# A six-stage decoder kernel: FFN halves in two PSUM banks, products in halves, norms without a negated mean, new orders

## The chip, the cores and the metric

The kernel runs on the eight NeuronCores of one Trainium2 chip. Each core computes its own 512 rows of the 4096, with no traffic between the cores. The metric is the device time of the slowest core, in us. Five engines work on a core: TensorE (PE in the profile, PEld its loading of weights), VectorE (DVE), ScalarE (ACT), GpSimd (POOL) and SyncE (SP, which here only issues DMAs). Each executes its own list of instructions in order and waits on semaphores.

## What is computed

Two decoder layers, with a residual and a layer norm behind each of six parts:

```python
x = _layernorm(x + attention_with_alibi(x))          # 16 heads of 16, 64 rows a sequence
x = _layernorm(x + attention_over_context(x, ctx))   # one head of 256
x = _layernorm(x + int8_ffn(x))                      # 256 -> 1024 -> 256, rows rounded to +-127
x = _layernorm(x + fourier_attention(x))             # per-head FFT, normed, cumulated, inverse
x = _layernorm(x + int8_cross_attention(x, ctx, mask))
x = _layernorm(x + experts(x))                       # 8 experts, best 2, and a shared one
```

The FFN rounds twice: the rows of x, and the rows of gelu(...), each to integers by the row's largest value. The norm is

```python
(x - mean(x)) / sqrt(var(x) + eps)
```

## The kernel before

A core has four tiles of 128 rows, and the six parts are stages through which each tile goes: ALIBI, WIDE, FFN, FOURIER, CROSS and EXPERTS (with ROUTING). The weights stay in SBUF. Work is software-pipelined over tiles and stages: while one tile is in FFN, the next is in WIDE and the one before it in FOURIER. The order is written out by hand: the table `DUE` gives each step of each stage, on each engine, a number per tile, and `schedule` (L300) sorts an engine's steps by these numbers. They do nothing but sort. Every engine then runs its list in order, so a step that waits holds up all that stands behind it on its engine.

Steps that the change touches, with their lines in the kernel before:

- Norms. `norm_vector` computes sums and moments on VectorE (L327, L330) and the negated mean (L333). `norm_rstd` takes the root on GpSimd (L345, L347), and `norm_apply` (L355), also on GpSimd, adds the negated mean and multiplies.
- Preparation. Four Fourier products fold DFT matrices into weights. The first two (L581) multiply the query and the key-value weights by the DFT matrix: two row chunks and two halves of the inner sum each, of 256 columns. The matrix is zero outside each head, and its columns are ordered by frequency and then by head.
- Expert weights. They come in 32 slices (L651). ScalarE scales a slice to a 16-bit high part (L656) and then in place (L657); GpSimd subtracts for the low part (L662). SP may load slice i only when the low part of slice i - 3 is done.
- Heads (ALIBI and CROSS). Queries and keys (L802), scores (L760), biased scores and row maxima (L936, L942), shift on GpSimd (L1027), exponentials (L919), transposes of probabilities (L815), ScalarE's copy (L906), and the products with the values (L859) in one step of 32 after both halves of the probabilities are copied.
- FFN. Rows are rounded (L1267), multiplied by the first weights (L1323), scaled (L1276), gelu (L1363), row maximum (L1280), rounding on GpSimd (L1234). Then four transposes of 128 columns into PSUM bank 2 (L1307, step `turned_0`), ScalarE's copy (L1348), four more transposes into the same bank (`turned_1`), a second copy, and eight products in bank 3 (L1340, `projected`), which VectorE scales and adds to the residual (L1295).
- Experts. A unit's gate and up products are six matmuls in one step (L1621); then the activation (L1657), a product on VectorE (L1684), transposes (L1633) and the down product (L1648).

The core of the FFN's TensorE steps:

```python
def half_turned(half):
    e.wait_ge(s.h_rounded, u + 1)
    if past(2 * u + half):
        e.wait_ge(s.ht_out, 2 * u + half)      # the copy before has left bank 2
    ...
if part == "projected":
    e.wait_ge(s.ht_out, 2 * (u + 1))           # both copies
    if past(u):
        e.wait_ge(ln.sum, count(ph, u - 1))    # VectorE has read the tile before
```

Of the kernel before, what the change touches and what calls it, by code (L numbers as in the profile page):

```python
# [72 lines left out]
def landed(u, n=1):  # L73
# [9 lines left out]
        (ALIBI, "load"): (1.1, 3.9, 5.7, 18.2),  # L83
        (WIDE, "load"): (32.9, 38.5, 42.5, 50.7),
        (CROSS, "load"): (46.1, 47.4, 73.2, 99.1),
        (EXPERTS, "store"): (190.7, 206.2, 213.7, 215.3),
        ("prepare", "values_out"): (2,),
        ("prepare", "rows"): (6.1,),
        ("prepare", "four"): (4.3,),
        ("prepare", "late"): (45.2,),  # L90
        ("prepare", "c0"): (25.2,),
        ("prepare", "ffn"): (17.7,),
        ("split", "load"): (3, 3.4, 4.8, 5.2, 17.3, 21.7, 24.8, 32.4, 38.1, 42.1, 44.3, 44.8, 47, 50.3, 54.7,
            61, 63.5, 66, 72.7, 74.1, 78.9, 87.3, 88.2, 89.1, 95.6, 98.7, 103.3, 113.5, 136.2, 137.1, 142.2,
            143.1),
        ("prepare", "small"): (2.5,),
# [12 lines left out]
        (WIDE, "rstd"): (58.4, 63.4, 70, 79.7),
        (FFN, "rows"): (65.9, 67.1, 78.9, 83.1),  # L110
        (FFN, "round"): (68.6, 76.9, 81.4, 89.7),
        (FFN, "rstd"): (75.3, 84.7, 90.8, 96.9),
        (FOURIER, "cross"): (89.1, 99.3, 105.5, 113.5),
        (FOURIER, "rstd"): (93, 103.3, 110.3, 120.3),
        (CROSS, "rows"): (96.2, 111.9, 134.5, 152),
        (CROSS, "shift"): (104.5, 106.5, 117.2, 118.6, 128, 129, 144.3, 145.5),
        (CROSS, "sum"): (119.6, 130, 148.4, 168.1),
        (CROSS, "rstd"): (121.1, 133, 151.1, 172.4),
        (ROUTING, "exp"): (125.9, 139.5, 161, 180.8),
        (EXPERTS, "rstd"): (168.8, 189.3, 203.4, 213.7),  # L120
        ("split", "low"): (16.3, 20.8, 23.8, 31.4, 37.1, 41.1, 42, 42.9, 43.8, 49.3, 53.7, 60, 62.5, 65, 71.8,
            72.7, 78, 86.3, 87.2, 88.1, 94.6, 97.7, 102.3, 112.6, 135.2, 136.1, 141.2, 142.2, 149.1, 150, 152.7,
            155.9),
    },
    "scalar": {
        (ALIBI, "keys"): (8.6, 14.6, 24.4, 36.2),
        (ALIBI, "values"): (10.6, 19, 31.3, 46.5),
        (ALIBI, "exp"): (16.4, 22.2, 25.4, 32, 35.6, 39.9, 42.3, 46),
        (ALIBI, "probs"): (21.7, 24.9, 33.4, 34.8, 40.5, 43.6, 48.7, 53.5),
        (ALIBI, "turned"): (29.4, 42.8, 48.2, 57),  # L130
        (WIDE, "x_turned"): (39.7, 49.2, 55.8, 64.2),
        (WIDE, "queries"): (43.3, 52.4, 58.5, 67.2),
        (WIDE, "exp"): (48, 54.7, 62.1, 74),
        (WIDE, "values"): (49.6, 55, 63.4, 74.9),
        (WIDE, "probs"): (49.5, 58.7, 63.2, 74.7),
        (FFN, "x_turned"): (63, 67.6, 74.2, 83.5),
        (FFN, "gelu"): (65.9, 71.1, 77, 86.3),
        (FFN, "turned_0"): (70.6, 79.1, 83.9, 91.7),
        (FFN, "turned_1"): (72.1, 81.6, 85.4, 93.1),
        (FOURIER, "x_turned"): (78, 87.4, 93.6, 99.8),  # L140
        (FOURIER, "square"): (80.6, 89.9, 97, 106.1),
        (FOURIER, "turned"): (88.2, 98.3, 103.9, 112.2),
        (CROSS, "turned"): (96.8, 108.7, 117.1, 127.4, 145.6, 166.5),
        (CROSS, "keys"): (100.1, 112.5, 121.9, 134.5),
        (CROSS, "values"): (107.1, 116.3, 128.4, 152.6),
        (CROSS, "exp"): (105.6, 107.9, 118.5, 119.6, 130.5, 131, 148.6, 149.6),
        (CROSS, "probs"): (109.1, 110, 120.2, 121.5, 131.9, 132.4, 155.7, 156.4),
        (ROUTING, "x_high"): (123.6, 136.6, 158.7, 177.9),
        (EXPERTS, "silu"): (127, 127.9, 134.3, 135.7, 136.4, 138.7, 139.8, 141.1, 142, 144, 146.7, 146.9, 152.4,
            153.4, 154.6, 156.2, 157.2, 161.4, 162.3, 163.6, 164.5, 165.8, 168.5, 169.4, 170.7, 173.3, 174.6,  # L150
            175.5, 177.7, 178.8, 181.2, 182.1, 183.9, 184.8, 186.1, 187, 188.4, 190.6, 191.5, 194.1, 195, 197.5,
            198.9, 199.8, 202.5, 203.8, 204.7, 206.1),
        (EXPERTS, "h_high"): (141.3, 145.1, 149.1, 153.6, 156.9, 162.7, 166, 169.8, 172.4, 174.4, 182.5, 185.2,
            190.8, 194.3, 196.5, 200, 202.9, 205.2, 207.8, 210.6),
        ("prepare", "fourier"): (29.9, 36.7, 37.1, 38.5),
        ("prepare", "ffn_round"): (50.4, 51.4, 56, 59.8),
        ("prepare", "heads_turned"): (40.9, 45.5),
        ("prepare", "heads_scales"): (44.1,),
        ("split", "high"): (11.3, 16.9, 22.7, 30.4, 32.6, 33.9, 37.6, 38.8, 41.4, 44.6, 52.6, 57.5, 58.9, 60.7,
            67.8, 68.7, 69.6, 78.3, 79.6, 82, 92.2, 93.8, 101.3, 102.2, 113.7, 117.6, 123.9, 124.7, 144.2,  # L160
            145.9, 150.1, 154.8),
    },
    "vector": {
        (ALIBI, "keys"): (7.7, 13.7, 23.5, 34.8),
        (ALIBI, "biased"): (11.9, 12.5, 17.2, 18.4, 28.1, 31.5, 38.6, 39.9),
        (ALIBI, "largest"): (14.5, 17.8, 19, 19.6, 28.8, 32.9, 39.3, 42.9),
        (ALIBI, "inverse"): (26.7, 38, 46.9, 55.3),
        (ALIBI, "outputs"): (27.8, 38.3, 47.1, 55.6),
        (ALIBI, "projected"): (32.1, 44.8, 50.1, 59.5),
        (ALIBI, "stats"): (32.5, 45.2, 50.6, 59.9),  # L170
        (ALIBI, "moments"): (33.5, 46.2, 51, 60.7),
        (ALIBI, "minus_mean"): (34.7, 47.9, 51.2, 61.4),
        (WIDE, "keys"): (44.3, 52.8, 58.9, 69.3),
        (WIDE, "max"): (47.5, 54.2, 61.6, 71.2),
# [1766 lines left out]
```

## Time and profile before

| what | value |
|---|---|
| runs | 225.72, 226.98 and 253.91 us, median 226.98 |
| profiled execution | 225.11 us, its span on the slowest core 223.1 us |
| spans of the eight cores | 219.9 to 223.1 us |
| busy share of the span | TensorE 91%, VectorE 68%, ScalarE 59%, GpSimd 47% |
| mean granted clock of TensorE | 0.982 to 0.994 |

The run of 253.91 us was disturbed and is left out of comparisons. The span runs from the first to the last instruction of a core; the profiled execution's time is 2.0 us longer. Lines are those of the kernel before. Matmuls overlap in the profile: the time of one holds its way through the array, so a group of n takes less than n times the mean of one.

### The profile page before, as it was taken

To read this page: it belongs to the slowest core of one execution; us is meant where nothing else is said; L and a number is where in the kernel's file an instruction comes from. 1 tells how busy PE (TensorE), PEld (TensorE's weight loads), DVE (VectorE), ACT (ScalarE), POOL (GpSimd) and SP (SyncE) were. 2 spreads that over 40 slices of the span, in tenths; PEclk is the share of its full clock that TensorE was granted. 3 is DMA by queue.
4 is the path that set the end of the run, shared out by engine and by line. 5 is a ranking of instruction groups with operands and counts; after the bars stand their busy time and mean duration, and the time that the engine had idled before them with its cause. 6 is when DMAs were issued, how large, how long until landed. Compare 5 with 4: busy or idle time off the path is not lost.

```text
span 223.1 us, 5190 instructions; the slowest of 8 cores (219.9 to 223.1 us)
## 1 busy us (share of the span) xinstructions
PE 202.9 (91%) x1863; PEld 157.8 (71%) x1863; DVE 151.8 (68%) x480; ACT 132.7 (59%) x303; POOL 104.9 (47%) x156
## 2 busy tenths in 40 slices
PE   8869999999999877878998798999999999999990
PEld 8747879889787554556577676678877777777780
DVE  0345399883788979989999798597448746733722
ACT  2133539998889988474865799539834332333410
POOL 2017316777377757886643945576622313020203
PEclk9995899999999999999999999999999999999998
DMA  6999993249612031212201000220000000000001
GB/s 136 274 328 286 287 275 100 88 104 334 215 37 75 10 97 37 55 56 79 64 1 40 0 3 0 76 62 18 0 3 0 3 0 0 3 25 0 3 24 50
DMA packets 10170, 18.10 MB, mean 81 GB/s; under 512 B 1824, under 2 KB 9120, under 8 KB 9632
## 3 DMA queue, kind: packets, MB, share of 16 engines
q1 hardware_dynamic: 10000, 17.75, 26.8%
q8 instruction: 15, 0.25, 0.4%
q14 instruction: 11, 0.09, 0.1%
q10 hardware_dynamic: 144, 0.01, 0.1%
HBM read 17.23 MB, written 0.52 MB: 80 GB/s over the span
## 4 chain that ended last, share of the span: by engine, by line
PE 40%; issue 4%; ACT 3%; POOL 2%; DVE 2%; POOLq 0%; ACTq 0%
PE ps L1621 19%; PE ps L1648 8%; PE ps L1633 3%; PE ps L760 2%; PE ps L859 1%; PE ps L843 1%; PE ps L815 1%; PE ps L802 1%; PE ps L1594 1%; POOL ln_odd_rstd L347 1%; PE ps L792 0%; ACT h_q_t L898 0%; POOL w_lo L662 0%; DVE w_c L991 0%; ACT w_staged L657 0%
## 5 line engine op out<-in xcount | busy, mean ns | idle before, releaser
L1621 PE MATMUL ps<-w_hi,shared 128*128 128x352 f16 x192 | 41.9, 313 | 0.0
L662 POOL TENSOR_TENSOR w_lo<-w_staged,w_hi 128x400 f16<-128x400 f32 x32 | 29.9, 944 | 14.8 <-ACT w_staged L657 14.8
L1657 ACT ACTIVATE ex_silu<-ps 128x176 f32<-128x176 f32 x48 | 15.2, 318 | 32.6 <-PE ps L1621 31.6
L1684 DVE SCALAR_TENSOR_TENSOR shared<-ex_silu,ex_coefs,ps 128x176 f32<-128x176 f32 x48 | 18.8, 395 | 15.3 <-ACT ex_silu L1657 14.7
L1027 POOL TENSOR_TENSOR h_scores<-h_scores,h_row_max 128x512 f32<-128x512 f32 x16 | 17.1, 1072 | 22.9 <-DVE h_row_max L942 22.6
L1648 PE MATMUL ps<-w_hi,shared 128*128 128x256 f16 (+1 forms) x136 | 25.2, 273 | 0.0
L1621 PEld LDWEIGHTS ps<-w_hi,shared 128*128 128x128 f16 x192 | 17.9, 98 | 7.8 <-issue 0.6
L1621 PE MATMUL ps<-w_lo,shared 128*128 128x352 f16 x96 | 22.2, 312 | 0.0
L1696 DVE TENSOR_TENSOR shared<-ps,shared 128x512 f16<-128x512 f32 (+1 forms) x20 | 12.1, 606 | 9.5 <-ACT shared L1672 9.3
L1648 PE MATMUL ps<-w_lo,shared 128*128 128x256 f16 (+1 forms) x68 | 18.5, 272 | 0.0
L656 ACT ACTIVATE w_hi<-w_staged 128x400 f16<-128x400 f32 x32 | 17.2, 536 | 0.0
L657 ACT ACTIVATE w_staged<-w_staged 128x400 f32<-128x400 f32 x32 | 17.0, 532 | 0.0
L1648 PEld LDWEIGHTS ps<-w_hi,shared 128*128 128x128 f16 (+1 forms) x136 | 13.3, 98 | 2.9 <-issue 1.0
L1565 POOL TENSOR_TENSOR ex_router<-euler,ex_router 128x9 f32<-128x9 f32 x4 | 7.3, 1818 | 16.2 <-DVE ex_router L1709 16.2
L1672 ACT CAST shared<-ps 128x512 f16<-128x512 f32 (+1 forms) x20 | 10.4, 518 | 7.6 <-PE ps L1633 6.9
L345 POOL TENSOR_SCALAR ln_odd_rstd<-ln_odd_mv 128x1 f32<-128x1 f32 x12 | 2.7, 226 | 25.7 <-DVE ln_odd_mv L330 25.6
L760 PE MATMUL ps<-h_k_masked,h_q_t 32*64 32x128 f32 x256 | 11.1, 289 | 3.2 <-ACT h_q_t L898 2.5
L1621 PEld LDWEIGHTS ps<-w_lo,shared 128*128 128x128 f16 x96 | 9.4, 98 | 4.9
L906 ACT COPY h_probs_t<-ps 128x512 f32<-128x512 f32 x16 | 9.3, 586 | 4.8 <-PE ps L815 4.8
L760 PEld LDWEIGHTS ps<-h_k_masked,h_q_t 32*64 32x64 f32 x256 | 7.1, 136 | 6.6 <-PE ps L760 2.6
L919 ACT ACTIVATE h_scores<-h_scores 128x512 f32<-128x512 f32 x16 | 10.0, 631 | 1.8 <-POOL h_scores L1027 1.6
L942 DVE TENSOR_REDUCE h_row_max<-h_scores 128x8 f32<-128x512 f32 x16 | 10.8, 680 | 0.2
(225 smaller groups left out, 511.7 us busy)
## 6 DMA issues: line engine op xcount, KB each, us to landing
w_staged<-in_experts SPq DMA_DIRECT2D x32, 200.0 KB, 2.7
shared<-in_ffn SPq DMA_DIRECT2D x1, 2048.0 KB, 11.6
shared<-in_four SPq DMA_DIRECT2D x1, 1920.0 KB, 13.3
w_late<-in_late SPq DMA_DIRECT2D x1, 1487.0 KB, 8.9
w_c<-in_c SPq DMA_DIRECT2D x1, 1024.0 KB, 7.5
h_x_t<-in_x_t SPq DMA_DIRECT2D x4, 128.0 KB, 10.0
early<-in_a_vo SPq DMA_DIRECT2D x1, 512.0 KB, 6.7
x_res<-in_x SPq DMA_DIRECT2D x1, 512.0 KB, 12.8
```

Source lines behind the costliest of these rows:

```text
L656: nc.scalar.activation(k.w_hi[:, i * EC:(i + 1) * EC], staged, ACT.Copy, scale=W_SCALE).then_inc(s_scaled, 1)
L657: nc.scalar.activation(staged, staged, ACT.Copy, scale=W_SCALE).then_inc(s_scaled, 1)
L662: e.tensor_tensor(k.w_lo[:, cols], we[:, i % STAGED, :], k.w_hi[:, cols], ALU.subtract).then_inc(k.w_lo_done, 1)
L760: m = e.matmul(S[64 * bt:64 * bt + 64, rg, at:at + P], s.qt[rows, p, c, 64 * bt:64 * bt + 64], s.kt[rows, c, :, 64 * bt:64 * bt + 64], sta ...
L942: e.tensor_reduce(s.mx[:, u % 2, heads], halves(u, half), X, ALU.max).then_inc(s.maxed, 1)
L1027: e.tensor_tensor(halves(u, half), halves(u, half), largest, ALU.subtract).then_inc(s.shifted, 1)
L1621: m = e.matmul(GU[i % 2][:, 0:2 * FE], xt[:, u % 2, a, n, :], gu[c][:, n, unit, :], start=(a + c + n == 0), stop=(a == 1 and n == KC - 1))
L1648: m = e.matmul(Y, ht[0:rows, a, n, :], dn[c][0:rows, n, :], start=(n + a + c == 0), stop=(a == 1 and n == NH - 1))
L1657: nc.scalar.activation(act[:, i % 2], GU[i % 2][:, 0:FE], ACT.Silu, scale=LOGIT).then_inc(s.silu, 1)
L1672: nc.scalar.copy(ht[0:rows, 0, n0:n0 + nn, :], HT[0:rows, 0:nn * P].rearrange("p (n i) -> p n i", n=nn)).then_inc(s.ht_out, 1)
L1684: e.scalar_tensor_tensor(out=h[:, u % 2, unit * FE:(unit + 1) * FE], in0=act[:, i % 2], scalar=co[:, u % 2, min(unit, E8):min(unit, E8) + ...
L1696: e.tensor_tensor(ht[0:rows, 1, n0:n0 + nn, :], HT[0:rows, 0:nn * P].rearrange("p (n i) -> p n i", n=nn), ht[0:rows, 0, n0:n0 + nn, :], AL ...
```

## The change

It has these parts:

1. Norms: the negated mean is gone (24 VectorE instructions, its semaphore and the wait on it). GpSimd subtracts the mean itself.
2. Fourier preparation: each of the 16 products of the first two sets multiplies only the 128 columns of the DFT matrix whose heads lie in its half of the inner sum, and writes these 128 columns, in runs of eight with gaps of eight, with no accumulation.
3. FFN: the transposed halves lie in banks 2 and 3, and the second product's result in the first columns of bank 2. The product is two steps, each after its own half's copy. The next tile's first transposes wait for VectorE's sum of the tile before.
4. Heads: the products with the values are two steps, each after its half of the probabilities is copied.
5. Steps are cut so that others can stand between: the alibi stage's queries and keys, the cross stage's key bias and queries on ScalarE, the scaling of an expert slice to its high part and in place, a unit's six expert products into three and three.
6. All orders are new. Among them: SP loads two expert slices and the second tile's rows ahead of the small constants, and the rows of x (512 KB) behind the FFN weights; on TensorE the third tile's queries and keys and the first tile's transposes of probabilities stand ahead of the first Fourier set; ScalarE copies both FFN halves of the first tile ahead of the next tile's gelu.

```diff
@@ norm_vector, norm_apply
-    if part == "minus_mean":
-        dve.wait_ge(ln.moments, count(ph, u))
-        dve.tensor_scalar(ln.minus[:, p, :], ln.mv[:, p, 0:1], -1.0, None, ALU.mult).then_inc(ln.negated, 1)
...
-    pool.wait_ge(ln.negated, count(ph, u))
     pool.wait_ge(ln.rstd, count(ph, u))
-    pool.tensor_scalar(out, ln.r[:, p, :], ln.minus[:, p, :], ln.rs[:, p, :], ALU.add, ALU.mult).then_inc(ln.x_ready, 1)
+    pool.tensor_scalar(out, ln.r[:, p, :], ln.mv[:, p, 0:1], ln.rs[:, p, :], ALU.subtract,
+                       ALU.mult).then_inc(ln.x_ready, 1)
@@ setup, tensor, "fourier"
-                        m = e.matmul(ps[:, 4 + i, c * D:(c + 1) * D],
-                                     four[("f_wq", "f_wkv")[i]][:, f, c * P:(c + 1) * P],
-                                     four["dft"][:, f, :], start=(f == 0), stop=(f == KC - 1))
+                        of_f = [m.rearrange("p (j h) -> p j h", h=H)[:, :, H // KC * f:H // KC * (f + 1)]
+                                for m in (ps[:, 4 + i, c * D:(c + 1) * D], four["dft"][:, f, :])]
+                        m = e.matmul(of_f[0], four[("f_wq", "f_wkv")[i]][:, f, c * P:(c + 1) * P], of_f[1],
+                                     start=True, stop=True)
@@ heads_attention, tensor, "weighed"
-            e.wait_ge(s.p_out, 2 * (base + u + 1))
...
+            u, half = divmod(t, 2)
+            e.wait_ge(s.p_out, 2 * (base + u) + half + 1)
+            if half == 0:
+                e.wait_ge(s.v_out, base + u + 1)
...
-            for n in range(8):
+            for n in range(4 * half, 4 * half + 4):
@@ quantised_ffn
-    HB, HT, XT, Y = ps[:, 0:2, :], ps[:, 2, :], ps[:, 0, 0:D], ps[:, 3, 0:D]
+    HB, HT, XT, Y = ps[:, 0:2, :], (ps[:, 2, :], ps[:, 3, :]), ps[:, 0, 0:D], ps[:, 2, 0:D]
...
-            if past(2 * u + half):
-                e.wait_ge(s.ht_out, 2 * u + half)
+            if half and past(u):
+                e.wait_ge(s.ht_out, 2 * u)
+            if half == 0 and past(u):
+                e.wait_ge(ln.sum, count(ph, u - 1))
...
         if part == "projected":
-            e.wait_ge(s.ht_out, 2 * (u + 1))
-            if past(u):
-                e.wait_ge(ln.sum, count(ph, u - 1))
-            for n in range(NF):
+            u, half = divmod(u, 2)
+            e.wait_ge(s.ht_out, 2 * u + half + 1)
+            for n in range(half * NF // 2, (half + 1) * NF // 2):
@@ experts, tensor
+    GATE_UP_STEPS = {name: [(a, c, n) for a, c in PARTS for n in range(KC)][at] for name, at in (
+        ("gate_up", slice(0, 3)), ("gate_up_end", slice(3, 6)))}
```

On SP, the order of the loads up to the attention weights is (w0 to w7 are expert slices, t0 to t3 the tiles' transposed rows):

```text
before: t0, keys, values, small, w0, w1, t1, four, w2, w3, t2, rows of x, w4, ffn, t3, w5, w6, c0
after:  t0, keys, values, w0, w1, t1, small, w2, w3, t2, four, t3, w4, w5, ffn, rows of x, w6, c0
```

## Rows read from the trace of the kernel before

**Rows 1.** The head of the page.

```profile
span 223.1 us, 5190 instructions; the slowest of 8 cores (219.9 to 223.1 us)
```

**Rows 2.** Stretches: length, busy us of each engine (instructions), granted clock, DMA share, GB/s.

```profile
20.00:24.00 4.00, 4.00 (x13) 3.18 (x13) 1.20 (x3) 0.73 (x2) 2.48 (x3) 0.53 1.07 255
...
24.00:60.00 36.00, 35.08 (x419) 30.97 (x418) 27.20 (x73) 29.12 (x72) 21.02 (x27) 1.00 0.67 204
60.00:100.00 40.00, 34.63 (x220) 24.97 (x219) 34.11 (x114) 32.83 (x65) 28.48 (x46) 1.00 0.18 52
100.00:140.00 40.00, 35.49 (x384) 25.87 (x382) 35.57 (x123) 29.34 (x62) 23.10 (x36) 1.00 0.09 26
140.00:217.50 77.50, 77.37 (x686) 58.63 (x682) 45.45 (x151) 34.74 (x91) 24.05 (x32) 1.00 0.05 15
```

**Rows 3.** Chain of waits: start, us, what; two of its pieces.

```profile
115.50 0.41 PE ps L792 x2
...
211.55 0.18 PE ps L1648 x2
```

**Rows 4.** Timeline of TensorE, 10 to 28 us: start, length, line, tiles [idle before].

```profile
16.18 1.88 PE L760 MATMUL ps<-h_k_masked,h_q_t 32*64 32x128 f32 x32 [1.63 <-ACT h_q_t L898]
...
19.95 3.78 PE L581 MATMUL ps<-shared 128*128 128x256 f32 x8
...
24.09 1.95 PE L802 MATMUL ps<-h_x_t,early 128*128 128x128 f32 x16
...
26.31 1.89 PE L581 MATMUL ps<-shared 128*128 128x256 f32 x8
```

**Rows 5.** Waits of TensorE by releaser: us in total, times, longest.

```profile
PE ps L1340 <- ACT diag L1348: 3.1, 4, 1.1
...
PE ps L1307 <- ACT diag L1348: 1.0, 2, 0.8
...
PE ps L1410 <- POOL x_res L355: 0.9, 1, 0.9
...
PE ps L859 <- ACT h_probs_t L906: 0.7, 1, 0.7
```

**Rows 6.** Timeline of the FFN stage, 73 to 98 us.

```profile
76.10 0.58 ACT L1348 ACTIVATE diag<-ps 128x512 bf16<-128x512 f32 x1
...
76.82 1.03 PE L1340 MATMUL ps<-w2q,diag 128*128 128x256 bf16 x8 [0.85 <-ACT diag L1348]
...
88.00 0.48 DVE L1295 SCALAR_TENSOR_TENSOR ln_even_sum<-ps,ff_scales,x_res 128x256 f32<-128x256 f32 x1
...
88.27 0.60 PE L1307 MATMUL ps<-w_a_small,h_scores 128*128 128x128 f32 x4
...
91.07 1.05 PE L1340 MATMUL ps<-w2q,diag 128*128 128x256 bf16 x8 [0.69 <-ACT diag L1348]
...
94.70 0.48 DVE L1295 SCALAR_TENSOR_TENSOR ln_even_sum<-ps,ff_scales,x_res 128x256 f32<-128x256 f32 x1
```

**Rows 7.** Line L333, the negated mean: durations in ns, and who waited for it.

```profile
L333 DVE TENSOR_SCALAR ln_even_minus_mean<-ln_even_mv x12: 133/144/155, 37.3 to 178.2; 128x1 f32<-128x1 f32 x12
...
  POOL x_res L355: 1.6, 4
```

**Rows 8.** Spans and mean granted clocks of two cores.

```profile
core 0: 219.9 us, clock 0.994
core 1: 223.1 us, clock 0.982
```

**Rows 9.** Timeline of GpSimd at the end.

```profile
218.46 0.55 POOL L355 TENSOR_SCALAR ex_out<-ln_odd_sum,ln_odd_minus_mean,ln_odd_rstd 128x256 f32<-128x256 f32 x1 [6.72 <-issue]
```

**Rows 10.** The page's DMA issues: KB, median us to landing.

```profile
shared<-in_ffn SPq DMA_DIRECT2D x1, 2048.0 KB, 11.6
```

**Rows 11.** Timeline of SP and VectorE, 17 to 42 us.

```profile
18.49 0.43 SPq L477 DMA_DIRECT2D shared<-in_ffn  x1
...
34.69 0.42 DVE L987 TENSOR_TENSOR ln_even_sum<-ps,x_res 128x256 f32<-128x256 f32 x1
```

More of the change, by code:

```diff
@@ L109 @@
[L109 to L123, printed above, removed]
+        (ALIBI, "apply"): (36.6, 44.5, 51.6, 59.9),
+        (WIDE, "apply"): (56.2, 62.4, 68.2, 78.1),
+        (FFN, "apply"): (73.8, 83.6, 89.2, 94.4),
@@ new lines @@
+        (FOURIER, "cross"): (86.6, 95.9, 103.4, 109.8),
+        (FOURIER, "rstd"): (90, 99.3, 107.3, 116.9),
+        (CROSS, "rows"): (100.8, 119.6, 129.9, 137.6),
+        (CROSS, "shift"): (102.4, 104, 113.9, 115.2, 124.4, 125.4, 140.3, 143.9),
+        (CROSS, "sum"): (116.2, 126.4, 145.1, 170),
+        (CROSS, "rstd"): (117.7, 128.4, 150.1, 171.5),
+        (ROUTING, "exp"): (122.6, 135, 158.7, 176.7),
+        (EXPERTS, "rstd"): (173, 185, 205.8, 210.2),
+        ("split", "low"): (10.8, 17.5, 21.6, 31.9, 32.8, 34.7, 39.1, 40, 40.9, 45, 49, 56.8, 58.1, 62.9, 69.4,
+            70.3, 75.4, 82.7, 84.1, 85.7, 94.9, 98.4, 101.5, 108.8, 130.6, 136.7, 141.3, 142.2, 151, 151.9,
+            153.8, 155.3),
@@ L153 @@
[L153 to L161, printed above, removed]
+        (ALIBI, "keys"): (8.8, 15.3, 21.8, 33.6),
@@ new lines @@
+        (FFN, "stats"): (72.1, 81.1, 87.5, 92.7),
+        (FFN, "moments"): (72.6, 81.6, 87.9, 93.2),
+        (FOURIER, "norms"): (79, 88.2, 94.7, 103.8),
+        (FOURIER, "invert"): (79.9, 80.2, 80.5, 81, 81.4, 81.8, 82, 83.5, 89.2, 89.6, 89.8, 90.1, 90.3, 92.3,
+            92.6, 93.1, 96.5, 96.7, 96.9, 97.1, 97.4, 97.6, 97.8, 98.1, 104.9, 105.1, 105.4, 105.6, 105.8, 106,
+            106.5, 106.9),
+        (FOURIER, "normed"): (83.7, 93.3, 99.2, 107.2),
+        (FOURIER, "products"): (85.9, 95.4, 102.5, 109.2),
@@ new lines @@
+        (WIDE, "x_turned"): (38.3, 45.8, 52.7, 60.6),
+        (WIDE, "qk"): (39.4, 47.4, 54, 63),
+        (WIDE, "scores"): (43.6, 51, 58.6, 68.4),
+        (WIDE, "values"): (44.2, 50, 57.6, 69.4),
+        (WIDE, "probs"): (46, 55.8, 60.9, 71.8),
+        (WIDE, "weighed"): (49.2, 56.7, 62, 73.1),
+        (WIDE, "projected"): (52.9, 59.2, 64.7, 74.8),
+        (FFN, "x_turned"): (60, 65.6, 70.6, 80.4),
+        (FFN, "hidden"): (61, 66.5, 72.1, 81.2),
+        (FFN, "turned_0"): (67.4, 77.7, 82.1, 88.6),
@@ L896, in scalar @@
                 m.then_inc(s.k_out, 1)
+        if part == ("queries" if cross else "keys"):
             for c in range(KC):
```

425 lines of the change are left out of this document (213 added, 212 removed), and 3 rows, old and new, of the table DUE.

## Prediction

> **What bounds the kernel now.** I read the page's head first: the span is 223.1 us and the profiled execution took 225.11, so 2.0 us lie around the span [rows 1]. Then the table of busy time by stretch [rows 2]. TensorE is busy 35.08 of 36 us, 34.63 of 40, 35.49 of 40 and 77.37 of 77.5 in the four stretches from 24 us to 217.5 us. Its idle time there is 0.92 + 5.37 + 4.51 + 0.13 = 10.9 us. The reader is to see two things: from 140 us on nothing but less TensorE work makes the kernel shorter, and between 24 and 140 us a better order can win 10.8 us at the very most. VectorE, with 34.11 of 40 us from 60 us on and 35.57 from 100 us on, is close behind. The chain of waits, read third, says the same: from 115.50 us to 211.55 us it runs almost without a break along TensorE [rows 3].
>
> Fourth, the waits of TensorE by releaser [rows 5] tell what the 10.8 us are. The largest is the second FFN product (L1340), which waited 3.1 us for ScalarE's copy of the transposed halves; the second half's transposes (L1307) waited 1.0 us for the first half's copy; the heads' value product (L859) 0.7 us for the copy of the probabilities; the transposes of the Fourier stage (L1410) 0.9 us for a normed row. Together 5.7 us. Last, the cores [rows 8]: the slowest one has the lowest clock, 0.982, the fastest one, 0.994, ended 3.2 us earlier. On the slowest core the granted clock was 0.53 in 20 to 24 us, near the lower of its two levels, 1.2 GHz, and before it fell TensorE had waited 1.63 us for the queries [rows 2, 4].
>
> **The change, part by part.**
>
> *Fourier preparation.* Sixteen products (L581) stream 128 columns in place of 256. At the full clock eight with 256 columns took 1.89 us, and sixteen float32 products with 128 columns took 1.95 us [rows 4]; eight of those are thus 0.97 us, and a set of eight saves 0.92. Two sets save 1.8 us. The first set took 3.78 us because it stood where the clock was low; the new order puts the products of the third tile's queries and keys there, so what the low clock costs is not saved and I count the full clock's price. Bounds: no saving if 128 scattered columns cost what 256 together cost, and 0.92 + 1.89 = 2.8 us if the first set still meets the low clock. I take 1.8: the 128-column row is the nearest, and TensorE has no idle time from 24 us on in which this would vanish.
>
> The pattern of the columns is the doubt: the result is now written in runs of eight values with gaps of eight. No row of the trace shows such a product. The Trainium skill, "SBUF — State Buffer", section "Door 1: The DMA port swizzle", says that a PSUM line holds two FP32 values and that any non-contiguous PSUM access slows matmuls significantly; by that rule this term would be 0 or a loss, and the sum -1.5 us or less of a gain.
>
> *FFN halves in two banks.* The second four transposes no longer wait for the first copy, and each half of the product waits for its own copy only. Four transposes take 0.60 us with their end; a copy began at 76.10 us and the product behind it started at 76.82, 0.72 us later [rows 6]. So a tile now goes: transposes 0.60, first copy and product's start 0.72, together 1.32 us, of which TensorE fills about 0.9 with its eight transposes; the second copy runs 0.6 us behind the first while TensorE has half of 1.05 us of product, about 0.1 to 0.2 us more. That is 0.6 us of waiting for a tile, 2.4 us for four, against 3.1 + 1.0 = 4.1 us [rows 5]: 1.7 us less. Bounds: 0 (VectorE is next, 34.11 of 40 us busy in this stretch [rows 2], and the time is waited for there) and 4.1 (other work fills every wait). I take 1.0.
>
> *Values in halves.* The first half of L859 now needs one copy. It can save half of a product or the wait itself, 0.7 us in all [rows 5]; bounds 0 and 0.7, I take 0.4.
>
> *Norms.* 24 VectorE instructions of 0.145 us go, 3.5 us on that engine, and GpSimd no longer waits for them: 1.6 us in four places [rows 7]. TensorE's own wait for a normed row was 0.9 us [rows 5]. Bounds 0 (the square root, not the mean, came last) and 1.6; I take 0.3. Were VectorE not covered, the 3.5 us would be the price of keeping them.
>
> *The end.* The third tile's last step on GpSimd sat at 218.46 us, 0.55 us, with the last tile's root behind it [rows 9]. Without the negated mean it is free earlier: 0.1, bounds 0 and 0.55.
>
> *Steps cut in two* (expert products, ScalarE's split of the weights, keys and queries). They hold the same instructions. The 24 products of a pair of units have waits before them already, and TensorE idles 0.13 us in 77.5 [rows 2]; a wait that is already fulfilled costs nothing that shows: 0.
>
> *What is given back.* The FFN's result now lies in the bank of the first half. The next tile's first transposes therefore wait for VectorE's sum, and everything behind them on TensorE with them. In the trace the second tile's sum ran from 88.00 for 0.48 us, and the third tile's transposes had started at 88.27 [rows 6]: 0.2 to 0.3 us lost there if nothing moves. I take 0.3.
>
> *The rows' load* (512 KB) goes behind the FFN weights on SP's queue. Those were issued at 18.49 us and landed 11.6 us later, at 30.1 [rows 10, 11]; a quarter of their bytes behind them is 2.9 us more, an estimate, so 33.0 us. Behind it wait GpSimd's adding of the bias and then whatever GpSimd has next, the fifth half's shift of scores; VectorE's first sum took place at 34.69 [rows 11]. It is covered by 1 us: 0, and one for one beyond.
>
> *The new order otherwise.* Of the 10.8 us, 5.1 are not named above. No row tells how many of them another order fills or adds: 0, with a third of it, 1.7, to either side.
>
> Sum: -1.8 - 1.0 - 0.4 - 0.3 - 0.1 + 0.3 = -3.3 us. Span 219.8, profiled time 221.8. The two undisturbed runs shown took 225.72 and 226.98, 0.6 and 1.9 us above the profiled one; with 0.9 for that I predict 222.7 us. That is 1.9% under the median of 226.98, and 3.3 of 225.1 are 1.5% of like against like.
>
> **The rivals.**
>
> *A, nothing takes the place of the waits.* FFN saves its 1.7, values 0.7, norms 0.9, the order 0.5 more: -1.8 - 1.7 - 0.7 - 0.9 - 0.5 - 0.1 + 0.3 = -5.4, 220.6 us. For it: the waits stand on TensorE's own path [rows 5]. Against: VectorE's 34.11 and 35.57 of 40 us.
>
> *B, the clock no longer falls on any core.* The wait of 1.63 us ahead of the fall becomes shorter by the keys' own step. Core 0 shows what that is worth, up to 3.2 us [rows 8]: 222.7 - 3.0 = 219.7. Against: one core's fall is enough to set the time.
>
> *C, the Fourier products are no cheaper.* Eight scattered products of 128 columns then take 1.89 us, as eight of 256 did [rows 4]: +1.8, 224.5 us. Against it speaks the 128-column row; for it, that no row has such a pattern; the change would then not do what it is written for in this part.
>
> *D, the shared bank makes it slower than before.* VectorE's third sum started at 94.70, 2.6 us after its product's end at 92.12 [rows 6]. If the three followers each meet half of that lag, 1.3 + 0.48 us, with 0.9 us of other TensorE work between for one of them, the waits are 4.4 us in place of the 0.3 counted: 226.8. Over 1.1 us for each of three the gain is gone. Against: the new list puts the sum ahead of the next tile's transposes by other TensorE steps.
>
> *E, the rows land late.* The sixth expert slice now stands ahead of the FFN weights on SP, and may go only when GpSimd has finished the second low part; a delay there moves both loads. Each us after 34.7 is one on GpSimd and TensorE; slower than before from a landing at about 38 us.
>
> **How the numbers follow.** My case 0.52, A 0.18, B 0.09, C 0.12, D 0.06, E 0.03. My case alone spans 221.0 to 224.4 (the order's 1.7). The range 219.6 to 225.8 leaves out D, E and half of B. About 2% is what a measurement of this kernel can tell from no change. Faster by more (under about 222): A, B and a tenth of my case, 0.32. Slower by more: a long D or E, 0.07. Within: 0.61.
>
> **What would show it.** L581 at about half its mean at equal clock (else C). TensorE's waits at the second FFN product near 2 us and none at L1307 for a copy (else the first FFN step is wrong). No new wait of L1307 on VectorE's sum over 0.5 us (else D). GpSimd's first adding of the bias before 34 us (else E). TensorE busy as now from about 137 us on, and the expert stage as long as now. The forecast fails if TensorE's idle time from 24 us on stays near 10.9 us.

## The result and the profile after

The changed kernel took 234.63 us, the median of 234.20, 234.34, 234.93 and 235.25; the kernel before, run beside it, 224.18, 225.72 and 226.98 (a fourth run, 253.91, was disturbed and is left out). The ratio is 1.043, 95% interval 1.038 to 1.048: slower, and 8.8 us above the upper end of the forecast range.

The head of the page after, then its busy time by engine and the first line of the chain that ended last, by engine and by line:

```profile
span 232.4 us, 5138 instructions; the slowest of 8 cores (229.1 to 232.4 us)
...
PE 204.7 (88%) x1861; PEld 159.3 (69%) x1863; DVE 151.9 (65%) x456; ACT 133.1 (57%) x303; POOL 121.3 (52%) x156
...
PE 54%; POOL 20%; DVE 13%; issue 4%; DMA 4%; ACT 2%; SPq 1%; POOLq 1%; DVEq 0%
```

All eight cores are longer, the fastest now 229.1 us against 219.9 [rows 8]. GpSimd (POOL) holds a fifth of the chain, which had run along TensorE [rows 3]. The stretches that answer to [rows 2], columns as there:

```profile
24.00:60.00 36.00, 35.14 (x424) 31.09 (x423) 29.04 (x75) 30.22 (x74) 22.00 (x27) 1.00 0.74 209
60.00:100.00 40.00, 32.76 (x192) 22.74 (x193) 29.89 (x93) 28.17 (x55) 31.50 (x42) 0.96 0.24 62
100.00:140.00 40.00, 32.36 (x333) 23.57 (x334) 32.40 (x106) 25.33 (x57) 26.62 (x35) 0.96 0.08 22
140.00:217.50 77.50, 75.28 (x667) 56.38 (x665) 47.40 (x157) 38.73 (x96) 29.86 (x35) 1.00 0.05 15
```

TensorE's idle time is 0.86 + 7.24 + 7.64 + 2.22 = 18.0 us, where it was 10.9. Of the 7.1 us that were added, 5.0 lie between 60 and 140 us; there GpSimd alone is busier than before, 31.50 and 26.62 of 40 us against 28.48 and 23.10, and VectorE and ScalarE are less busy. The granted clock is 0.96 in both stretches: parts of them run at the lower level, 1.2 GHz, which this core, core 4, did not have there in the kernel before. TensorE's waits over the whole execution, by releaser (in all, times, longest): those for a normed row come to 7.8 us, where they were 1.4 before. Then the line that they name, the norm's last instruction on GpSimd (durations in ns, minimum, median, maximum):

```profile
PE ps L1425 <- POOL x_res L353: 3.3, 3, 1.7
PE ps L1611 <- POOL x_res L353: 2.8, 3, 1.8
...
PE ps L1105 <- POOL x_res L353: 1.7, 2, 1.1
...
PE ps L1354 <- ACT diag L1363: 0.9, 2, 0.7
```

```profile
L353 POOL TENSOR_SCALAR x_res<-ln_even_sum,ln_even_mv,ln_even_rstd x12: 1232/1237/1242, 38.8 to 190.6; 128x256 f32<-128x256 f32 x12
L353 POOL TENSOR_SCALAR x_res<-ln_odd_sum,ln_odd_mv,ln_odd_rstd x8: 1232/1238/1240, 60.8 to 131.9; 128x256 f32<-128x256 f32 x8
L353 POOL TENSOR_SCALAR ex_out<-ln_odd_sum,ln_odd_mv,ln_odd_rstd x4: 1232/1232/1235, 192.8 to 228.8; 128x256 f32<-128x256 f32 x4
```

Adding the negated mean and multiplying had taken 0.55 us on the same tile [rows 9]; subtracting the mean and multiplying takes 1.237. That is 0.683 us more in each of 24 norms, 16.4 us of GpSimd. And it stands on the path that the other engines wait for. A piece of the chain of waits (start, length, what), from the time in which FFN and Fourier rows are normed:

```profile
97.08 1.12 POOL h_scores L1246
98.20 0.08 issue
98.28 0.24 POOL ln_even_rstd L344
98.60 0.58 POOL ln_even_rstd L346
99.18 0.09 issue
99.27 1.24 POOL x_res L353
100.51 0.21 POOL ln_odd_rstd L344
100.79 0.58 POOL ln_odd_rstd L346
101.38 0.09 issue
101.47 1.24 POOL x_res L353
102.83 0.43 DVE hc_x_scales L961
```

From 97.1 to 102.7 us GpSimd goes from one task to the next without a longer pause than 0.1 us. TensorE waits 1.03 us for the first of the two norms (L1425), VectorE 0.44 us for the second (L961). Theory 1 is thus: the subtracting form is slow on GpSimd, and nothing covers it. The rivals: the new order, the shared bank or the late rows (2), or both (3).

### The profile page after: what moved, and what is told of

Read it like the earlier page. It is cut to its first block, busy times and chain, and to the rows that moved or that the text cites. A ratio compares the mean times of both kernels' runs of the same rounds, so it can differ in the third digit from the quotient of the medians.

```text
span 232.4 us, 5138 instructions; the slowest of 8 cores (229.1 to 232.4 us)
## 1 busy us (share of the span) xinstructions
PE 204.7 (88%) x1861; PEld 159.3 (69%) x1863; DVE 151.9 (65%) x456; ACT 133.1 (57%) x303; POOL 121.3 (52%) x156
## 4 chain that ended last, share of the span: by engine, by line
PE 54%; POOL 20%; DVE 13%; issue 4%; DMA 4%; ACT 2%; SPq 1%; POOLq 1%; DVEq 0%
PE ps L1639 18%; PE ps L1667 9%; POOL x_res L353 9%; DMA w_a_small<-in_a_small 4%; PE ps L1652 3%; PE ps L765 3%; POOL w_lo L667 3%; PE ps L869 2%; PE ps L851 2%; POOL ln_odd_rstd L346 2%; PE ps L823 2%; POOL ln_even_rstd L346 2%; PE ps L810 2%; PE ps L803 1%; PE ps L1157 1%
## 5 line engine op out<-in xcount | busy, mean ns | idle before, releaser
L667 POOL TENSOR_TENSOR w_lo<-w_staged,w_hi 128x400 f16<-128x400 f32 x32 | 30.6, 963 | 13.8 <-ACT w_staged L662 13.8
L1639 PE MATMUL ps<-w_lo,shared 128*128 128x352 f16 x96 | 25.0, 320 | 0.0
L1639 PEld LDWEIGHTS ps<-w_hi,shared 128*128 128x128 f16 x192 | 18.4, 99 | 8.2 <-issue 0.8
L353 POOL TENSOR_SCALAR x_res<-ln_even_sum,ln_even_mv,ln_even_rstd 128x256 f32<-128x256 f32 x12 | 14.8, 1236 | 0.9
L765 PE MATMUL ps<-h_k_masked,h_q_t 32*64 32x128 f32 x256 | 11.6, 299 | 1.4 <-ACT h_q_t L910 0.7
L1652 PE MATMUL ps<-w_a_small,shared 128*128 128x128 f32 (+1 forms) x68 | 10.8, 274 | 0.0
L954 DVE TENSOR_REDUCE h_row_max<-h_scores 128x8 f32<-128x512 f32 x16 | 10.6, 674 | 0.1
```

The lines of the kernel that those rows point to most:

```text
L353: pool.tensor_scalar(out, ln.r[:, p, :], ln.mv[:, p, 0:1], ln.rs[:, p, :], ALU.subtract, ALU.mult).then_inc(ln.x_ready, 1)
L667: e.tensor_tensor(k.w_lo[:, cols], we[:, i % STAGED, :], k.w_hi[:, cols], ALU.subtract).then_inc(k.w_lo_done, 1)
L765: m = e.matmul(S[64 * bt:64 * bt + 64, rg, at:at + P], s.qt[rows, p, c, 64 * bt:64 * bt + 64], s.kt[rows, c, :, 64 * bt:64 * bt + 64], sta ...
L1639: m = e.matmul(GU[i % 2][:, 0:2 * FE], xt[:, u % 2, a, n, :], gu[c][:, n, unit, :], start=(a + c + n == 0), stop=(a == 1 and n == KC - 1))
L1652: m = e.transpose(HT[0:rows, (n - 4 * g) * P:(n - 4 * g + 1) * P], h[:, u % 2, n * P:n * P + rows], k.ident)
```

## The experiments

**1. The norm undone in the changed kernel.**

```diff
+    if part == "minus_mean":
...
+        dve.tensor_scalar(ln.minus[:, p, :], ln.mv[:, p, 0:1], -1.0, None, ALU.mult).then_inc(ln.negated, 1)
...
-    pool.tensor_scalar(out, ln.r[:, p, :], ln.mv[:, p, 0:1], ln.rs[:, p, :], ALU.subtract, ALU.mult)
+    pool.tensor_scalar(out, ln.r[:, p, :], ln.minus[:, p, :], ln.rs[:, p, :], ALU.add, ALU.mult)
```

> The changed kernel with the norm part alone undone: VectorE negates the mean again (24 instructions, each put right behind the mean and variance of its tile), GpSimd adds the negated mean and multiplies. Theory 1 (GpSimd's subtract-and-multiply is slow: 1.24 us where add-and-multiply took 0.554, 24 x 0.683 = 16.4 us more on GpSimd, between a tile's sum and its next stage): the apply takes 0.55 us again and the time falls from 234.6 to what was forecast, about 222.7 (221 to 225), with no fall of the clock after 60 us on any core. Theory 2 (the new order, the shared bank or the late rows cost the time; the norms are harmless): it stays at 232 to 235 us. Theory 3 (both): 227 to 231.

Measured: 224.86 us, ratio to before 0.999 (0.996 to 1.003). The apply took 553 to 560 ns again, GpSimd's busy time fell from 121.3 to 104.4 us. Theory 1 holds for the whole of the loss, 234.6 - 224.9 = 9.7 us. The expectation missed in two things: by the ratio the rest of the change gains 0.2 us where the forecast without the norms' term had 3.0, and the clock does still fall after 60 us on five cores.

**2. The norm alone in the kernel before** (the same edit the other way round).

> The kernel before with the norm part alone: no negated mean, GpSimd subtracts the mean and multiplies; order, banks and products are the old ones. Theory 1: each of 24 applies takes 1.24 us and the time rises by 8 to 14 us, to 234 to 240. Theory 2: no change or a gain of up to 0.3 us, about 226. Theory 3: 229 to 233.

Measured: 236.01 us, ratio 1.048 (1.038 to 1.058), 10.7 us more than its kernel before. The apply took 1.23 us. The loss needs no new order and no new bank.

**3. Six forms of the norm's last instruction.**

```diff
+    if ph == ALIBI:      m = pool.tensor_scalar(out, r, mean, rs, ALU.add, ALU.mult)
+    elif ph == WIDE:     m = pool.tensor_scalar(out, r, mean, None, ALU.subtract)
+    elif ph == FFN:      m = pool.tensor_scalar(out, r, rs, mean, ALU.mult, ALU.subtract)
+    elif ph == FOURIER:
+        pool.tensor_scalar(out[:, 0:P], r[:, 0:P], mean, rs, ALU.subtract, ALU.mult)
+        m = pool.tensor_scalar(out[:, P:D], r[:, P:D], mean, rs, ALU.subtract, ALU.mult)
+    elif ph == CROSS:    m = pool.tensor_scalar(out, r, rs, mean, ALU.mult, ALU.add)
+    else:                m = pool.tensor_scalar(out, r, 0.25, rs, ALU.subtract, ALU.mult)
```

> The changed kernel with another form of the norm's last instruction on GpSimd in each stage (the output is then not the reference's): ALiBi adds the mean and multiplies, Wide subtracts the mean alone, FFN multiplies by the root and subtracts the mean, Fourier subtracts and multiplies in two halves of 128 columns, Cross multiplies and adds, Experts subtracts a constant and multiplies. Theory 1a (the subtraction is what is slow, wherever it stands): ALiBi and Cross 0.55 us; FFN and Experts 1.24; Wide about 0.9 to 1.24; a Fourier half about 0.65 (half, as it goes by the element). Theory 1b (the operand is slow, a column of the pair of mean and variance in place of a column of its own): ALiBi, FFN and Cross 1.24 us, Experts 0.55. Theory 1c (a pair with a multiplication and an addition has a faster way than all others): as 1a, but Wide's single subtraction is at 0.55 or below if the pair is what matters.

The six forms in that order, durations in ns (Fourier's two halves are L361 and L362):

```profile
L355 POOL TENSOR_SCALAR x_res<-ln_even_sum,ln_even_mv,ln_even_rstd x4: 553/553/554, 38.3 to 63.1; 128x256 f32<-128x256 f32 x4
L357 POOL TENSOR_SCALAR x_res<-ln_odd_sum,ln_odd_mv x4: 935/944/947, 59.2 to 82.9; 128x256 f32<-128x256 f32 x4
L359 POOL TENSOR_SCALAR x_res<-ln_even_sum,ln_even_rstd,ln_even_mv x4: 1231/1233/1237, 77.8 to 102.2; 128x256 f32<-128x256 f32 x4
L361 POOL TENSOR_SCALAR x_res<-ln_odd_sum,ln_odd_mv,ln_odd_rstd x4: 804/808/811, 97.6 to 129.6; 128x128 f32<-128x128 f32 x4
L362 POOL TENSOR_SCALAR x_res<-ln_odd_sum,ln_odd_mv,ln_odd_rstd x4: 792/796/805, 98.3 to 130.4; 128x128 f32<-128x128 f32 x4
L364 POOL TENSOR_SCALAR x_res<-ln_even_sum,ln_even_rstd,ln_even_mv x4: 554/554/554, 131.2 to 188.1; 128x256 f32<-128x256 f32 x4
L366 POOL TENSOR_SCALAR ex_out<-ln_odd_sum,ln_odd_rstd x4: 1161/1162/1162, 189.6 to 226.3; 128x256 f32<-128x256 f32 x4
```

The same operand costs 0.553 us with an addition and 1.233 with a subtraction: 1b falls, 1a holds. Addition and multiplication, in either order, are the quick pair; a subtraction alone, with half the arithmetic, takes 0.944, against 1c. No run has an addition alone beside it, and none shows why GpSimd needs longer for a subtraction. Half the columns cost 0.80 us where 1a had 0.65: between 128 and 256 columns lie 0.43 us, so by a straight line through the two points, an estimate, some 0.37 us of the slow form don't depend on the columns.

**4. GpSimd negates the mean itself.**

```diff
+    pool.tensor_scalar(ln.minus[:, p, :], ln.mv[:, p, 0:1], -1.0, None, ALU.mult).then_inc(ln.negated, 1)
     pool.tensor_scalar(ln.rs[:, p, :], ln.mv[:, p, 1:2], EPS, None, ALU.add).then_inc(ln.eps, 1)
```

> The changed kernel, with GpSimd negating the mean itself (one instruction on 128x1 ahead of the root, about 0.23 us by its neighbour that adds the epsilon) and then adding and multiplying; VectorE keeps the 24 instructions less. Theory 1: the apply takes 0.55 us; GpSimd has 24 x 0.45 = 10.8 us less than the changed kernel; the time is that of the undone norm plus up to 0.23 us for each of some six stages in a row, 222.5 to 225. If VectorE's 3.5 us counted, it is instead faster than the undone norm by 0.3 to 1 us. Theory 2: 231 to 234 us.

Measured: 229.99 us, ratio 1.023 (1.016 to 1.030). The negation took 0.235 us in the median, the apply 0.554. So 24 x 0.235 = 5.6 us more on GpSimd than in experiment 1 cost 5.1 us, where at most 1.4 (0.23 in each of six stages) had been expected; and VectorE's 3.5 us that were saved bought nothing that shows.

**5. One instruction a norm less on GpSimd than in experiment 1.**

```diff
-        dve.tensor_scalar(ln.minus[:, p, :], ln.mv[:, p, 0:1], -1.0, None, ALU.mult).then_inc(ln.negated, 1)
+        dve.scalar_tensor_tensor(out=ln.minus[:, p, :], in0=ln.mv[:, p, :], scalar=EPS, in1=k.signs[:],
+                                 op0=ALU.add, op1=ALU.mult).then_inc(ln.negated, 1)
-    pool.tensor_scalar(ln.rs[:, p, :], ln.mv[:, p, 1:2], EPS, None, ALU.add).then_inc(ln.eps, 1)
-    pool.tensor_tensor(ln.rs[:, p, :], ln.rs[:, p, :], k.half[:, 0:1], ALU.pow).then_inc(ln.rstd, 1)
+    pool.tensor_tensor(ln.rs[:, p, :], ln.minus[:, p, 1:2], k.half[:, 0:1], ALU.pow).then_inc(ln.rstd, 1)
```

> The changed kernel with the norm undone and one instruction less on GpSimd: VectorE's instruction that negated the mean now works on mean and variance together (adds the epsilon to both, multiplies by -1 and 1; the mean is off by 1e-5), so GpSimd's adding of the epsilon, 0.22 us in 24 places, goes. GpSimd's negation of 0.23 us had cost 5.1 us (224.9 to 230.0). Theory O (what costs is GpSimd's time): 24 x 0.22 = 5.3 us less work there, 220 to 221.5. Theory L (what costs is the length of the chain from a tile's sum to its normed row): the chain is shorter by 0.22 minus VectorE's 0.15 only, so within 1.5 us of 224.9.

Measured: 225.73 us, ratio 1.003 (0.999 to 1.007): no gain, though GpSimd's busy time fell from 104.4 to 98.1 us. Theory O falls and L fits: what left GpSimd was replaced in the chain by VectorE's part. In this kernel the mean carries the epsilon too, so its output is not quite the reference's.

**6. The same GpSimd work, but behind the apply** (in the kernel of experiment 1).

```diff
+    pool.tensor_scalar(k.spare[:, len(k.spares) % 4, 0:96], k.ones[:, 0:96], k.half[:, 0:1], k.half[:, 1:2],
+                       ALU.subtract, ALU.mult)
```

> The changed kernel with the norm undone, and directly behind each apply a useless instruction on GpSimd (128x96, constants, a scratch tile) of about 0.68 us: GpSimd's work is as long as in the changed kernel, but the chain from the sum to the normed row is not. Theory L (length of the chain): within 1.5 us of 224.9. Theory O (GpSimd's time): 232 to 235, as the changed kernel. Between, 227 to 231: both count, the extra work delays the next tile's root.

Measured: 231.61 us, ratio 1.026 (1.017 to 1.035), GpSimd busy 120.5 us, as in the changed kernel; the extra instruction took 0.700 us. It is the case between, so L alone does not hold either: 24 x 0.70 = 16.8 us behind the norms cost 6.8 us, 16.4 us within them 9.7. So both count, the length of the chain more; how the two share the loss stays open, as the first 0.235 us in the chain cost 5.1 us (experiment 4) and the 0.45 beyond it 4.6.

**7 and 8. The slow form in eight norms of 24**, of the last two stages and of the first two.

```diff
-    pool.tensor_scalar(out, ln.r[:, p, :], ln.minus[:, p, :], ln.rs[:, p, :], ALU.add, ALU.mult)
+    if ph in (CROSS, EXPERTS):      # in the other kernel: (ALIBI, WIDE)
+        pool.tensor_scalar(out, ln.r[:, p, :], ln.mv[:, p, 0:1], ln.rs[:, p, :], ALU.subtract, ALU.mult)
+    else:
+        pool.tensor_scalar(out, ln.r[:, p, :], ln.minus[:, p, :], ln.rs[:, p, :], ALU.add, ALU.mult)
```

> The changed kernel with the norm undone in four stages; GpSimd subtracts (1.24 us) only in Cross and Experts, 8 applies of 24. On the changed kernel the loss against the undone one stood at 5.8 us at Cross's first scores, 8.6 at the first routing, 10.4 at the end (medians over the cores). Theory P (only the norms ahead of the first expert work count, as from 140 us on TensorE always has other work): 1 to 3 us above 224.9, from Cross's first one or two tiles alone, so 226 to 228. Theory O (GpSimd's time counts wherever it is): a third of 9.7, 3.2 us: 228 and more.

> The changed kernel with the norm undone in four stages; GpSimd subtracts (1.24 us) only in ALiBi and Wide, 8 applies of 24. On the changed kernel the loss stood at 0.8 us at the first FFN tile and 2.7 us at the first Fourier tile. Theory P: 2 to 4 us above 224.9, 227 to 229, more than the late eight. Theory O: 3.2 us, as the late eight.

Measured: late 228.78 us, ratio 1.013 (1.007 to 1.019); early 228.18, 1.011 (1.006 to 1.015). That is 3.9 and 3.3 us above experiment 1, or 3.1 and 2.6 by the ratios: each eight cost about a third of the whole. Theory P, which had the late ones cheaper, is not borne out. In the late kernel TensorE's transposes for the routing start 0.9, 1.8, 2.4 and 2.6 us later than in experiment 1 for the four tiles (medians over the cores): Cross's norms carry most of it, each on the way to its tile's first expert work. The last of Experts' four norms stands at the kernel's end; that its 0.68 us is added there outright is argued and not measured apart.

**9. The apply on VectorE, form unaltered.**

```diff
 def norm_vector(k, dve, ph, part, u):
+    if part == "apply":
+        norm_apply(k, dve, ph, u, k.x[:, u, :])
```

> The changed kernel with the norm's last instruction moved, unaltered in form, from GpSimd to VectorE in the first five stages (the expert stage's stays on GpSimd). VectorE's other instructions on 128x256 with two scalars took 0.36 to 0.46 us, so 20 x 0.4 = 8 us more on VectorE and 20 x 1.24 = 25 us less on GpSimd. Theory L (the length of the chain from a tile's sum to its normed row is what counts): the chain is shorter by 0.15 us than with the old form on GpSimd, 222 to 225. Theory V (VectorE, busy 34 to 35 of 40 us between 60 and 140 us, becomes the bound, and its queue stands behind GpSimd's root in each norm): 226 to 230. If the subtracting form is slow on VectorE too, 1.2 us each: 234 and more.

Measured: 232.13 us, ratio 1.027 (1.019 to 1.034): theory V's side, and above its 226 to 230. VectorE's busy time is 161.3 us, 8.2 more than in experiment 1; how much of the loss comes from its work, from its queue behind GpSimd's roots and from what follows was not parted. VectorE's applies, and the GpSimd instructions that run beside two of them, from the timeline:

```profile
38.10 1.12 DVE L326 TENSOR_SCALAR x_res<-ln_even_sum,ln_even_mv,ln_even_rstd 128x256 f32<-128x256 f32 x1
47.44 0.41 DVE L326 TENSOR_SCALAR x_res<-ln_even_sum,ln_even_mv,ln_even_rstd 128x256 f32<-128x256 f32 x1
...
67.15 0.81 DVE L326 TENSOR_SCALAR x_res<-ln_even_sum,ln_even_mv,ln_even_rstd 128x256 f32<-128x256 f32 x1
```

```profile
38.03 1.04 POOL L1012 TENSOR_TENSOR h_scores<-h_scores,h_row_max 128x512 f32<-128x512 f32 x1
...
67.09 0.72 POOL L1226 TENSOR_TENSOR x_res<-x_res,w_late 128x256 f32<-128x256 f32 x1
```

Alone, the subtracting form takes VectorE 0.41 us; of the two engines it is slow on GpSimd only. Begun 0.06 or 0.07 us after an instruction of GpSimd, it ends 0.15 us after that one has ended: 1.12 and 0.81 us.

**10. The Fourier products alone, in the kernel before.** The largest term of the forecast by itself.

```diff
-    m = e.matmul(ps[:, 4 + i, c * D:(c + 1) * D], ..., four["dft"][:, f, :], start=(f == 0), stop=(f == KC - 1))
+    m = e.matmul(of_f[0], ..., of_f[1], start=True, stop=True)      # every second run of eight columns
```

> The kernel before with the Fourier part alone: each of the sixteen products of the first two sets streams 128 columns in place of 256. With the norms undone the whole rest of the change gained 0.4 us of the 3.0 forecast; this run sizes the largest term. Theory A (the terms hold and something in the new order gives them back): TensorE is bound here, 1.8 us less, ratio 0.990 to 0.994. Theory B (the work saved early only moves waits: the stages behind it are set by other engines or by loads): within 0.5 us of the kernel before, and TensorE's idle time is larger by what its busy time is smaller.

Measured: 225.99 us, ratio 1.005 (1.003 to 1.008): theory A falls, and the time is even 1.2 us longer, outside theory B's 0.5. Two cores of which the clock did not fall before 216 us can be set side by side: core 0 of the kernel before (219.9 us, clock 0.994) and core 1 of this one (219.8 us, clock 0.994). The products by line from 8 to 60 us, of before:

```profile
L859 PE MATMUL ps<-v_pairs,h_probs_t 128*64 128x34 f32 x128 | 4.5, 225 | 0.0
...
L581 PE MATMUL ps<-shared 128*128 128x256 f32 x16 | 3.9, 386 | 0.0
```

And of this kernel, where L583 is the Fourier product and L860 the heads' values (busy us and mean ns, then idle us just before):

```profile
L860 PE MATMUL ps<-v_pairs,h_probs_t 128*64 128x34 f32 x128 | 4.5, 224 | 0.8 <-ACT h_probs_t L907 0.8
...
L583 PE MATMUL ps<-shared 128*128 128x128 f32 x16 | 2.2, 281 | 0.5 <-DMA shared<-in_four 0.5
```

The products are 1.7 us shorter. Of that, 0.5 is waited for the load of the Fourier weights and 0.8 for ScalarE's copy of the probabilities: waits that the long products had covered.

That is B's mechanism, but not the whole of it. The slowest core of the profiled execution, core 2 (223.5 us, clock 0.974), in two stretches, columns as in [rows 2]:

```profile
24.00:27.00 3.00, 2.23 (x54) 1.89 (x53) 2.82 (x8) 1.63 (x4) 2.24 (x3) 1.00 0.93 263
27.00:31.50 4.50, 4.41 (x46) 3.47 (x39) 4.37 (x13) 0.82 (x3) 0.00 (x0) 0.62 0.94 293
```

In the first TensorE idles 0.77 us, the wait for the copy; in the second its clock falls, and so it does on core 5; no core of the kernel before has a fall there. In the five runs that the ratio rests on, the slowest core's clock was 0.972 to 0.974, against 0.982 in the median of before. Their cores with a clock of 0.995 or more took 218.8 to 220.0 us (four cores), those of before beside them 219.5 to 221.3 (nineteen). So up to about a microsecond may be gained where the clock stays up; the slowest core, which sets the time, does not have it. These runs don't size the two shares.

**11. FFN alone, in the kernel before.** The banks and halves as in the change, the second transposes placed directly behind the first.

> The kernel before with the FFN part alone: the transposed halves in two banks, the second product in two halves, both halves' transposes side by side (the old order had other work between them). Theory A: 1.0 us less (0 to 4.1), and TensorE's waits for the copies of the halves fall from 4.1 to about 2 us. Theory B: the waits fall likewise, but the time is within 0.5 us, as TensorE waits for VectorE or a normed row in place of them.

Measured: 226.79 us, ratio 1.009 (1.006 to 1.013): not A's gain, and 2.0 us longer, outside B's 0.5. TensorE around the second Fourier tile, on a core with a clock of 0.998 (221.1 us):

```profile
86.61 1.03 PE L1302 MATMUL ps<-w1q,ff_x_t 128*128 128x512 bf16 x4
87.48 1.04 PE L1318 MATMUL ps<-w2q,diag 128*128 128x256 bf16 x8
...
90.21 0.41 PE L1406 MATMUL ps<-w_a_small,early 128*128 128x128 f32 x2 [1.27 <-DVE early L1495]
```

And on core 0 of the kernel before, the same steps:

```profile
85.75 1.04 PE L1323 MATMUL ps<-w1q,ff_x_t 128*128 128x512 bf16 x4
...
87.91 1.05 PE L1340 MATMUL ps<-w2q,diag 128*128 128x256 bf16 x8 [0.69 <-ACT diag L1348]
...
89.08 0.41 PE L1427 MATMUL ps<-w_a_small,early 128*128 128x128 f32 x2
```

The wait for the copy is gone and the second product is 0.4 us earlier. But with all transposes ahead of it the next tile's first product (L1302) is 0.9 us later, and VectorE, on the same core, stands for it before it comes to the Fourier rows:

```profile
87.68 1.28 DVE L1252 SCALAR_TENSOR_TENSOR h_scores<-ps,ff_scales,w_late 128x1024 f32<-128x1024 f32 x1 [0.58 <-PE ps L1302]
...
89.38 0.69 DVE L1495 TENSOR_TENSOR early<-ps,fa_inverse 128x512 f32<-128x512 f32 x1
```

TensorE then waits 1.27 us for those rows. That is the wait that B named; it belongs to the order of this experiment, not to that of the change.

**12. All edits but the norms, in the old order.**

> All edits of the change but the norms, in the order of the kernel before: every step that is cut in two has its second half directly behind its first, and FFN's two sets of transposes stand side by side. Theory A: 2.9 us less than before (Fourier 1.8, FFN 1.0, values 0.4, given back 0.3), ratio about 0.987, and faster than the changed kernel with the norm undone (0.999), so the new order cost about 2.5 us. Theory B: within 0.5 us of before, as the changed order is: the edits gain nothing anywhere.

Measured: 225.15 us, ratio 1.003 (1.000 to 1.007). Theory B by its time: it is not the new order that eats the gain. With the new order the same edits stood at 0.999, so that order is worth 0.4%, if anything.

## Why the prediction was wrong, step by step

**Norms: this step failed.** It counted what goes (24 VectorE instructions, GpSimd's waits of 1.6 us) and took -0.3. It gave no price to what changes: the apply itself, whose pair of operations becomes another. No row of before shows that pair, and the step set no bound above zero for it. Measured, it is +0.683 us in 24 places and +9.7 us of time (10.7 alone). The row with 0.55 us stood among the prediction's own rows, used for the end of the kernel only. No rival had a name for what came either: those on the slower side were the shared bank and the late rows. The stated chance of 0.07 for slower stood on these two alone.

**Fourier preparation: price about right, worth wrong.** The two sets in the changed kernel's timeline, and between them eight products with 128 columns in one run:

```profile
24.46 1.06 PE L583 MATMUL ps<-shared 128*128 128x128 f32 x8
28.80 1.16 PE L803 MATMUL ps<-h_x_t,early 128*128 128x128 f32 x8
30.69 1.06 PE L583 MATMUL ps<-shared 128*128 128x128 f32 x8
```

Eight took 1.06 us where 0.97 was foretold and 1.89 had been needed [rows 4]: rival C is out. (The test set up ahead, half the mean of one product, was the wrong measure: that mean fell from 386 to 281 ns in experiment 10, as it holds the way through the array; the time of the group halves nearly.) By the Trainium skill, "SBUF — State Buffer", section "Door 1: The DMA port swizzle", the scattered result should have made them significantly slower; the trace differs, 1.06 us with runs of eight columns and 1.16 with one run, and the measurement decides. The failing words are "TensorE has no idle time from 24 us on in which this would vanish". Experiment 10 shows the opposite: of 1.7 us saved on an engine that is 97% busy between 24 and 60 us, 1.3 came back as waits for a load and for ScalarE.

**FFN halves.** The waits did go, further than foretold: 0.9 us at the second product (L1354) where about 2 had been expected, and none at the transposes for a copy. But other waits took their place. Core 3 of experiment 1, whose clock did not fall before 217 us, at WIDE's queries and keys (L1126) and FFN's first product (L1348):

```profile
PE ps L1126 <- ACT wa_x_t L1198: 1.8, 2, 1.4
PE ps L1348 <- ACT ff_x_t L1384: 1.0, 2, 0.5
```

Core 0 of before has neither. From 24 to 217 us TensorE is busy 178.65 us on that core 3 against 179.70 on core 0 of before, and idle that much longer, 14.35 us against 13.30. The term's lower bound, 0, was right as a size, but its reason, VectorE next in line, only in part: these 2.8 us are waited for ScalarE, and the wait for VectorE in experiment 11 belongs to that experiment's order. The trace names no wait of the transposes on VectorE's sum, so D is out too.

**Rows' load: right.** The rows made GpSimd wait 1.3 us on the slowest core, and its first bias add began at 32.75 us, on all cores by 32.8, before 34. E is out; what the new place of the load costs in time was not tried by itself.

**Values in halves, the end, steps cut in two** were not tried by themselves; with Fourier and FFN they come to 0.2 us (experiment 1) or to none (12).

**The clock.** Rival B asked whether the fall near 17 us would go. In experiment 1 it is absent on seven cores of eight, in the kernel before on three, and that bought nothing: five cores now had a fall between 114 and 138 us, where two had had one. Core 0 there, as an example (stretch, then as in [rows 2]):

```profile
16.00:24.00 8.00, 7.64 (x123) 6.97 (x125) 6.27 (x16) 5.48 (x13) 4.89 (x5) 1.00 0.86 212
110.00:138.00 28.00, 24.99 (x280) 18.68 (x279) 23.73 (x82) 20.88 (x47) 15.71 (x24) 0.94 0.03 9
```

Its three cores without a fall before 215 us took 219.3, 220.2 and 221.2 us, and core 0 of before 219.9: the clock hides no large gain there. In the changed kernel all eight cores had at least one such fall after 78 us. On the slowest, one came at 136.7 us, 2.2 us after this:

```profile
134.53 0.41 PE L1611 MATMUL ps<-w_a_small,x_res 128*128 128x128 f32 x2 [1.78 <-POOL x_res L353]
```

Such falls are part of the norms' price, but the smaller one. In the changed kernel's runs four cores had a clock of 0.995 or 0.996 and still took 227.7 to 230.9 us, median 230.6; in three sets of runs, cores of the kernel before at 0.995 or more took 219.7 to 220.2 in the median. So most of the loss is there where the clock hardly fell.

**TensorE busy as before from 137 us on: wrong**, 2.2 us idle from 140 to 217.5 us against 0.1. The test on TensorE's idle time failed with it: 18.0 us, not under 10.9, and with the norms undone still 0.30 + 4.73 + 4.81 + 0.74 = 10.6 on the slowest core. One reading of before was too smooth as well: of the chain "almost without a break along TensorE" from 115.50 us on, 5.7 us up to 137 us belong to ScalarE and VectorE.

## What to carry to other kernels

Price the instruction that a change leaves behind, not only the ones that it takes out: another operation in the same instruction is another instruction until a row shows its time. On a kernel whose order is fitted this tightly, ask of saved TensorE work which wait it was covering; here 1.7 us of products brought the slowest core no time. And a short step that every tile passes six times is dear: 24 times 0.235 us on GpSimd cost 5.1 us.

## What was not expected of the hardware

On GpSimd, 128x256 float32 with two scalars of a column each took 0.554 us as addition and multiplication in either order, 1.237 as subtraction and multiplication, and 0.944 as a subtraction of one scalar alone. VectorE took 0.41 us for the slow one, but up to 1.12 when GpSimd had begun an instruction just before. The Trainium skill, "SBUF — State Buffer", section "Who interferes with whom", says that VectorE's faster modes need the port pair that it shares with GpSimd, and that the one who comes second is blocked for the whole instruction of the first; the two rows of experiment 9 agree: both end 0.15 us after GpSimd's instruction.
